# Depthwise convolution on blocks of (row parity, x) with four shifted copies of y

**Trace summary.** The page is one execution under the profiler, slowest core; times in us unless marked ns, Lnnn a source line. Parts: engine busy times, 40 slices in busy tenths (PEclk is TensorE's granted clock), DMA queues, the critical chain, the costliest instruction groups (busy, mean ns, idle before and its releaser), DMA issues.

```text
span 90.4 us, 2470 instructions
## 1 busy us (share of the span) xinstructions
PE 82.8 (92%) x1024; PEld 70.8 (78%) x1024; DVE 45.6 (50%) x157; ACT 41.2 (46%) x143; POOL 29.1 (32%) x37
## 2 busy tenths in 40 slices
PE   4973999989999999999999999979969999999980
PEld 3652897778787887878888787768849999999970
DVE  4125147686566565665747566599981113122120
ACT  4064447567575775757667575720001113122120
POOL 5958779999999940000000000000000000000000
PEclk9999579999999999999999999999999999999999
DMA  1899999818999999999400000000000033033041
GB/s 29 245 278 228 282 232 330 216 45 134 111 106 121 128 123 103 115 123 127 47 0 0 0 0 0 0 0 7 0 0 0 7 116 116 7 123 123 6 171 62
DMA packets 6074, 8.73 MB, mean 97 GB/s; under 512 B 544, under 2 KB 4656, under 8 KB 5872
## 3 DMA queue, kind: packets, MB, share of 16 engines
q1 hardware_dynamic: 5728, 8.11, 50.1%
q0 software_dynamic: 192, 0.37, 1.7%
q10 hardware_dynamic: 144, 0.10, 0.3%
HBM read 6.66 MB, written 1.92 MB: 95 GB/s over the span
## 4 chain that ended last, share of the span: by engine, by line
PE 73%; DVE 13%; DMA 4%; ACT 4%; issue 2%; DVEq 0%; POOLq 0%
PE p_gates L389 13%; PE p_gates L385 10%; PE p_gates L392 10%; DVE y L352 8%; PE p_skip L404 7%; PE p_hT L398 7%; PE p_dw L467 6%; PE p_gates L467 6%; PE p_skip L467 6%; PE p_hT L467 5%; DMA bnv<-in_bn 4%; PE p_hT L399 4%; ACT L260 1%; DVE bias_of L370 1%; DVE h L338 1%
## 5 line engine op out<-in xcount | busy, mean ns | idle before, releaser
L251 POOL MEMSET toep<- 32x5376 f32 x4 | 18.3, 4572 | 0.2
L328 DVE TENSOR_TENSOR prod<-cell 128x96 f32<-128x96 f32 x32 | 8.5, 267 | 18.0 <-ACT cell L265 18.0
L389 PE MATMUL p_gates<-wg,hT 112*128 112x192 f32 x60 | 17.3, 371 | 0.0
L265 ACT ACTIVATE cell<-p_gates 128x192 f32<-128x192 f32 x32 | 10.5, 329 | 14.4 <-PE p_gates L392 14.4
L385 PE MATMUL p_gates<-wg,xa 128*128 128x192 f32 x64 | 16.7, 347 | 0.0
L392 PE MATMUL p_gates<-wg,xr 112*128 112x192 f32 x64 | 15.9, 333 | 0.6 <-DMA wg<-in_w_gates 0.6
L404 PE MATMUL p_skip<-hT,wk 112*128 112x128 f32 x64 | 12.8, 282 | 0.3 <-ACT hT L275 0.2
L392 PEld LDWEIGHTS p_gates<-wg,xr 112*128 112x128 f32 x64 | 11.3, 193 | 1.1 <-DMA xr<-in_x_r 1.1
L398 PE MATMUL p_hT<-ident,h 128*112 128x128 f32 x32 | 10.2, 320 | 2.0 <-DVE h L338 2.0
L344 DVE TENSOR_TENSOR y_rows<-p_skip,xa 128x128 f32<-128x128 f32 x32 | 11.9, 372 | 0.0
L389 PEld LDWEIGHTS p_gates<-wg,hT 112*128 112x128 f32 x60 | 9.5, 197 | 3.1 <-ACT hT L275 0.3
(11 more groups left out here) (57 smaller groups left out, 93.6 us busy)
## 6 DMA issues: line engine op xcount, KB each, us to landing
toep<-table SPq DMA_DIRECT2D x8, 336.0 KB, 15.1
out<-o_rows SPq DMA_DIRECT2D x5, 256.0 KB, 2.1
xa<-in_x_a SPq DMA_DIRECT2D x1, 1024.0 KB, 11.2
xa<-in_x_a SPq DMA_DIRECT2D x1, 512.0 KB, 6.7
xr<-in_x_r SPq DMA_DIRECT2D x1, 512.0 KB, 12.2
table<-parted SPq DMA_DIRECT2D x1, 336.0 KB, 5.5
xa<-in_x_a SPq DMA_DIRECT2D x2, 128.0 KB, 3.1
xa<-in_x_a SPq DMA_DIRECT2D x1, 256.0 KB, 5.0
```

The source lines that it names most:

```text
L251: pool.memset(toep[32 * q:32 * (q + 1), :, 1 - q % 2], 0.0).then_inc(toep_padded, 1)
L265: nc.scalar.activation(cell[s][:, FEAT:], p_gates[s][:, 0:GATES], ACT.Sigmoid).then_inc(acted[s], 1)
L328: nc.vector.tensor_tensor(prod[s][:, :], cell[s][:, 2 * FEAT:4 * FEAT], cell[s][:, 0:2 * FEAT], ALU.mult).then_inc(multiplied[s], 1)
L389: nc.tensor.matmul(p_gates[s][:, 0:GATES], hT[s][:, :], wg[0:KH, 1, :], start=False, stop=False)
```

**Starting point.**

- median of 3 runs: 92.58 us (92.09 to 92.65)
- the profiled execution: 92.25 us, span 90.4 us
- TensorE (PE) busy: 82.8 us, 92%, 1024 records
- VectorE (DVE) busy: 45.6 us, 50%
- ScalarE (ACT) busy: 41.2 us, 46%
- GpSimd (POOL) busy: 29.1 us, 32%
- HBM read, written: 6.66 MB, 1.92 MB
- first and last depthwise matmul start: 67.6 us, 87.5 us
- mean granted TensorE clock: 0.98

**Task.**

```python
def step(carry, h_row):
    _h, c = carry
    s = lax.conv_general_dilated(_h, w1, (1,), ((1, 1),), ...) + h_row
    o, f, i, g = jnp.split(jax.nn.sigmoid(s), 4, axis=1)
    c = f * c + i * g
    _h = o * jnp.tanh(c)
    return ((_h, c), _h)
...
y = x + skip(out_h)                     # 1x1 convolution, masked, plus a bias
out = bn_eval(dwconv(y, w_lk, 1), ...)  # 13x13
for w, r in ((w_b0, 1), (w_b1, 1), (w_b2, 2), (w_b3, 3), (w_b4, 4), (w_b5, 5)):
    out = out + bn_eval(dwconv(y, w, r), ...)   # 5x5, 7x7, 7x7, 3x3, 3x3, 3x3
```

**Modification.** The partitions now hold four blocks of (row parity, x), one in each quadrant of 32; the four copies of y differ in the row pair at which they start. One matmul of 128 x 32 thus sums over eight rows, and two calls (`CALLS`) cover the 13 rows of the kernel: 96 channels x 2 = 192 matmuls in four column tiles, 112 or 128 columns wide. The Toeplitz blocks fill all 128 partitions, come from a larger table in runs of 64 words, and are loaded half by SyncE and half by GpSimd; the zeroing on GpSimd is gone. VectorE turns each pair of rows as soon as it is there, into `turned` (row pairs 0 to 6), and DMAs of SyncE and GpSimd copy it into the four quadrants of `y`. The last row pair is turned into `y` in three pieces for each stream, and three DMAs for each piece, on SyncE and ScalarE, copy it to the other quadrants. The skip matmul and the residual have 96 rows or columns in place of 128. VectorE alone evacuates, and 2 filler matmuls stand before the depthwise stage instead of 14. The host's layout of inputs and output follows.

```diff
-CPQ = C // QUADS
-SPARE = 32 - CPQ
-XH = W // 2
-PB = 2 * H
-ROW = XH * B
+HOMES = C // 32
+RP = H // 2
+REACH = 3
+CALLS = 2
+SLOTS = RP + REACH
+NG = C // QUADS
+PER_HOME = NG // HOMES
 K = 13
-HALVES = 2
-NG = CPQ // HALVES
-NB_OUT = NG * HALVES
-SETS = 4
-STORES = ((0, 2), (2, 4), (4, 6), (6, 8), (8, 10), (10, 11), (11, 12))
-REACH = K // 4
-SHIFTS = (0, -1, 1, -2, 2, -3, 3)
-PITCH = K + 1
-HALF = PITCH // 2
-TROWS = 2 * H
-TABLE = TROWS * PITCH
-WINDOW = H * PITCH
-ABOVE = H - 1 - K // 2
+TAPS = K + 4
+SPAN = 2 * W
+WORDS = 2 * CALLS
+PHASE = 2 * SPAN * WORDS
+TABLE = QUADS * PHASE
+RUN = W * WORDS
+ABOVE = W - 1 - K // 2
+BIAS_ROW = 6
+QUAD_ORDER = (0, 2, 1, 3), (2, 0, 3, 1)
+COPIED = ((0, 2), (2, 4), (4, 6), (6, 7))
+ORDER = ((0, 0), (0, 1), (1, 0), (0, 2), (1, 1), (1, 2))
+BANK = 4
+EVACUATED = ((0, 4), (4, 8), (8, 12), (12, 16), (16, 20), (20, 22), (22, 24))
...
-WARM_HOP = 14
+WARM_HOP = 2
...
-        wk = sb("wk", [KH, 2, 128])
+        wk = sb("wk", [KH, 2, C])
...
-        y_rows = sb("y_rows", [128, STREAMS, XH, BS, 2, H])
-
-        y = sb("y", [128, 32, STREAMS, XH, BS])
+        y_rows = [sb(f"y_rows{s}", [C, 2, PIX]) for s in range(STREAMS)]
+
+        turned = sb("turned", [C, RP - 1, 32, STREAMS, BS])
+
+        y = sb("y", [128, SLOTS, C, STREAMS, BS])
...
-        parted = sb("parted", [C, 2, TROWS, 2, HALF])
-
-        toep = sb("toep", [128, CPQ, 2, WINDOW])
-        o_rows = sb("o_rows", [128, NG, HALVES, ROW])
+        folded = sb("folded", [C, K, TAPS])
+
+        parted = sb("parted", [C, QUADS, 2, SPAN, 2, CALLS])
+
+        toep = sb("toep", [128, C, RUN])
+        o_rows = sb("o_rows", [128, NG, PIX])
...
-        p_out = (p_dw[0], p_hT[0]), (p_dw[1], p_gates[0]), (p_gates[1], p_hT[1]), (p_skip[0], p_skip[1])
+        p_out = p_dw[0], p_dw[1], p_gates[0], p_hT[0], p_gates[1], p_hT[1]
...
+        def load_toep(eng, rp):
+
+            eng.wait_ge(table_stored, 16 * (2 * HOMES - 1))
+            for quad in QUAD_ORDER[rp]:
+                p = 32 * quad + W * rp
+                eng.dma_start(toep[p:p + W], bass.AP(
+                    table.tensor, (QUADS - 1 - quad) * PHASE + rp * SPAN * WORDS,
+                    [[WORDS, W], [TABLE, C], [1, RUN]])).then_inc(toep_loaded[rp], 16)
+
+        def copy_rows(eng, lo, hi, quads):
+
+            for s in range(STREAMS):
+                eng.wait_ge(row_turned[s], hi)
+            for home in range(HOMES):
+                for quad in quads:
+                    k = (quad - home) % QUADS
+                    eng.dma_start(
+                        y[32 * quad:32 * (quad + 1), lo + k:hi + k, 32 * home:32 * (home + 1)].rearrange(
+                            "p r c s b -> p r (c s b)"),
+                        turned[32 * home:32 * (home + 1), lo:hi].rearrange("p r c s b -> p r (c s b)")).then_inc(
+                        y_copied[quads[0] // 2], 16)
+
+        def copy_last(eng, home):
+
+            eng.wait_ge(last_turned[home], STREAMS)
+            for k in range(1, QUADS):
+                quad = (home + k) % QUADS
+                eng.dma_start(
+                    y[32 * quad:32 * (quad + 1), RP - 1 + k, 32 * home:32 * (home + 1)].rearrange(
+                        "p c s b -> p (c s b)"),
+                    y[32 * home:32 * (home + 1), RP - 1, 32 * home:32 * (home + 1)].rearrange(
+                        "p c s b -> p (c s b)")).then_inc(last_copied[home], 16)
...
-            sp.wait_ge(folded_ready, 2)
-            sp.dma_start(table, parted[:, :, :, :, :].rearrange("c x r o e -> c (x r o e)")).then_inc(table_stored, 16)
-            sp.wait_ge(table_stored, 16)
-            for q in range(QUADS):
-                for xp in range(2):
-                    p = 32 * q + H * xp
-                    sp.dma_start(toep[p:p + H, :, q % 2], bass.AP(
-                        table.tensor, (2 * q * CPQ + xp) * TABLE,
-                        [[PITCH, H], [2 * TABLE, CPQ], [1, WINDOW]])).then_inc(toep_loaded, 16)
-
-            for lo, hi in STORES:
-                sp.wait_ge(act_evacuated, hi)
-                sp.wait_ge(dve_evacuated, hi)
+            sp.wait_ge(folded_ready, 4 * CALLS)
+            for home in range(HOMES):
+                rows = slice(32 * home, 32 * (home + 1))
+                for lo, hi, to in ((home, QUADS, 0), (0, home, QUADS - home)):
+                    if hi > lo:
+                        sp.dma_start(table[rows, to * PHASE:(to + hi - lo) * PHASE],
+                                     parted[rows, lo:hi].rearrange("c k r j o a -> c (k r j o a)")).then_inc(
+                            table_stored, 16)
+
+            load_toep(sp, 0)
+            sp.wait_ge(y_padded, 2)
+            for lo, hi in COPIED:
+                copy_rows(sp, lo, hi, (0, 1))
+            for home in (0, 2):
+                copy_last(sp, home)
+
+            for n, (lo, hi) in enumerate(EVACUATED):
+                sp.wait_ge(evacuated, n + 1)
                 sp.dma_start(out[:, lo:hi].rearrange("p g n -> p (g n)"),
-                             o_rows[:, lo:hi].rearrange("p g h n -> p (g h n)")).then_inc(stored, 16)
-            sp.wait_ge(stored, 16 * len(STORES))
+                             o_rows[:, lo:hi].rearrange("p g n -> p (g n)")).then_inc(stored, 16)
+            sp.wait_ge(stored, 16 * len(EVACUATED))
...
-            for xp in range(2):
-                nc.gpsimd.tensor_copy(
-                    parted[:, xp, ABOVE:ABOVE + K].rearrange("c r o e -> c r e o"),
-                    folded[:, :, xp:xp + PITCH].rearrange("c r (e o) -> c r e o", o=2)).then_inc(folded_ready, 1)
-
-
-            pool.wait_ge(folded_ready, 2)
-            for q in range(QUADS):
-                if q:
-                    pool.wait_ge(toep_padded, q)
-                pool.memset(toep[32 * q:32 * (q + 1), :, 1 - q % 2], 0.0).then_inc(toep_padded, 1)
+            for rpo in range(2):
+                for a in range(CALLS):
+                    for rp in range(2):
+                        at = 1 + rp - rpo + 2 * QUADS * a
+                        nc.gpsimd.tensor_copy(
+                            parted[:, :, rp, ABOVE:ABOVE + K, rpo, a],
+                            folded[:, :, at:at + 2 * QUADS - 1:2].rearrange("c x k -> c k x")).then_inc(
+                            folded_ready, 1)
+            for n, lo in enumerate((0, RP)):
+                pool.memset(y[:, lo:lo + REACH], 0.0).then_inc(y_padded, 1)
+            load_toep(pool, 1)
+            pool.wait_ge(y_padded, 2)
+            for lo, hi in COPIED:
+                copy_rows(pool, lo, hi, (2, 3))
...
+            copy_last(act, 1)
...
-                nc.vector.tensor_tensor(
-                    y_rows[:, s, :, :, :, t].rearrange("c x b p -> c x p b"),
-                    p_skip[s][:, 0:PIX].rearrange("c (x p b) -> c x p b", p=2, b=BS),
-                    xa[:, t, s].rearrange("c (x p b) -> c x p b", p=2, b=BS), ALU.add).then_inc(y_ready[s], 1)
-
-            def turn(s):
+                nc.vector.tensor_tensor(y_rows[s][:, t % 2], p_skip[s][0:C, 0:PIX], xa[0:C, t, s], ALU.add).then_inc(
+                    y_ready[s], 1)
+
+            def turn(s, r):
+
+                dve.wait_ge(y_ready[s], 2 * r + 2)
+                nc.vector.transpose(turned[:, r, :, s].rearrange("p c b -> p b c"),
+                                    y_rows[s][:, :, :].rearrange("p r (x b) -> p b (r x)", b=BS)).then_inc(
+                    row_turned[s], 1)
+
+            def turn_last(s):
 
                 dve.wait_ge(y_ready[s], H)
-                nc.vector.transpose(y[:, :, s].rearrange("p i x b -> p (x b) i"),
-                                    y_rows[:, s].rearrange("p x b q t -> p (x b) (q t)")).then_inc(y_turned, 1)
+                for home in range(HOMES):
+                    rows = slice(32 * home, 32 * (home + 1))
+                    nc.vector.transpose(y[rows, RP - 1, rows, s].rearrange("p c b -> p b c"),
+                                        y_rows[s][rows].rearrange("p r (x b) -> p b (r x)", b=BS)).then_inc(
+                        last_turned[home], 1)
...
+                    if t % 2 == 0:
+                        turn(s, t // 2 - 1)
...
-                turn(s)
+                if s == 0:
+                    dve.wait_ge(y_padded, 2)
+                turn_last(s)
 
             dve.wait_ge(bias_ready, 1)
-            for g in range(NG):
-                dve.wait_ge(group_done, g + 1)
-                nc.vector.tensor_scalar(o_rows[:, g, 1], p_out[g % SETS][1][:, g // SETS * ROW:(g // SETS + 1) * ROW],
-                                        bias_g[:, 2 * g + 1:2 * g + 2], None, ALU.add).then_inc(dve_evacuated, 1)
+            for lo, hi in EVACUATED:
+                dve.wait_ge(bank_done, lo // BANK + 1)
+                sums, biases = bass.broadcast_tensor_aps(
+                    p_out[lo // BANK][:, lo % BANK * PIX:(lo % BANK + hi - lo) * PIX].rearrange(
+                        "p (g n) -> p g n", n=PIX),
```

(127 more changed lines are left out.)

**Forecast.** The prediction took recurrence, turning of y on VectorE and depthwise matmuls in series to set the end, then a short evacuation and store: 92.6 - 8.5 - 5 - 0.5 + 2 = 80.6, predicted as 80.5 us, range 76.5 to 88.5.

**Effect.** Run time went up by 7.4%.

The change makes the kernel slower. It takes 100.4 us (median of four runs, 98.64 to 101.39) against 92.36 us before on the same chip; the ratio is 1.074, 95% interval 1.062 to 1.086. The ratio is taken from the two fast ones of the four runs (98.64 and 99.72 us), as the other two, the profiled one among them, were over 1.5% slower than the fastest. The prediction was 80.5 us, with a range of 76.5 to 88.5. The profiled execution took 101.08 us, with a span of 99.3 us.

A forecast was written before the change was run, and what follows sets the result against it.

The forecast's parts named there:

- The depthwise stage: Depthwise matmuls on TensorE: 384 records, four every 0.12 us whatever their width, take 11.5 us, 8.5 less than before.
- The rival forecast that four column tiles: Depthwise matmuls: tiles reading the same 128 partitions do not run side by side, stage stays 20 us, kernel 89; no separate chance.
- The turning of y: VectorE transposes: seven eighths done inside the recurrence, in 256-element pieces of 0.46 us, saving some 5 us at the end.
- The skip matmul: Skip matmul in the recurrence: narrowing from 128 to 96 columns is worth under 1 us; 0.5 us in the sum.
- The last copies: Last copies of y: they hide behind matmuls that don't need them, if they land in 2 to 3 us.
- I add 2 us for this: Toeplitz load growing from 2.7 to 3.1 MB in 256-byte runs, 5.5 MB of y copies queued behind: 2 us added.
- the strongest way to be slower: Short runs under half the old byte rate, TensorE waits 14 us or more, kernel 94 us; slower by over 1%: 0.07.

**Why the prediction was wrong.**

**The main cause.** The new kernel is slower, 100.4 us against 92.4, because TensorE stands idle for 21.4 us, from 63.1 to 84.5 us, behind DMA traffic. That traffic is a Toeplitz load of 3.1 MB that moves at 97 GB/s, with 5.5 MB of copies of y piled up behind it. Two properties of the load make it so, and each costs by itself. Each transfer writes only 16 partitions, and that sets the pace: 98 GB/s with runs of 24 KB, 97 with 256 bytes. And the runs of 256 bytes hold up SyncE's queue. It sends each as a packet of its own, while GpSimd's queue sends 4096 bytes in one, and the DMA engines moved about as many packets from one queue as from the other: from 36 to 44 us 6 GB/s for SyncE's half of the load and 90 for GpSimd's. So SyncE's half was in only at 69.6 us, GpSimd's at 47.9, and SyncE's 24 copies, 2.75 MB, passed behind it, from 66.6 to 84.4 us, at 199 GB/s once they were alone. With the same runs but each transfer spread over all 128 partitions the kernel took 84.0 us; with long runs and still 16 partitions it took 87.2; with both it took 79.2, every copy still in place. Leaving the copies out and keeping the slow loads gave 80.1. The kernels with other loads do not compute the convolution, so these numbers show the cause and not a finished repair.

**The depthwise stage: the number right, in part by luck.** The forecast was 11.5 us for the stage in place of some 20, at 0.12 us for each four matmul records. It took 11.6, but for another reason: a quicker pace and a slower clock cancelled. Four records now take 0.109 us at 128 columns and 0.096 us at 112, and would need 9.8 us in all (48 x 0.109 + 48 x 0.096). Most of the rest is the clock: TensorE had been idle, the granted clock had fallen to 0.50, the lower of its two levels (1.2 GHz), and the first 64 records took 3.26 us where 64 like them took 1.75 at full clock. Before, the pace did not depend on the width; now it does, so what limits the stage has changed. The rival forecast that four column tiles on the same 128 partitions would not run side by side fell with these numbers.

**The turning of y: right, one term mis-sized.** The forecast was that turning the rows of y inside the recurrence saves 5 us; y was ready for TensorE at 63.1 us instead of 67.5, so it saved 4.4. A 256-element piece takes 0.66 us, not the 0.46 of the long transpose's rate.

**The skip matmul: wrong, but small.** The forecast was that narrowing this matmul from 128 to 96 columns saves up to 1 us, and put 0.5 us into its sum. The 96 channels are the stationary operand here; the moving one stays 128 columns wide. The matmul record went from 282 to 279 ns, only the weight load from 195 to 168, and the recurrence did not get shorter.

**The last copies: right in the main.** The forecast had the copies of the last row pair land in 2 to 3 us and hide behind matmuls that don't need them. With wide, long loads they landed in 2.0 to 3.6 us and TensorE waited 0.7 us for them. In the changed kernel they took 5.1 to 9.8 us in the busy queues, but were in before TensorE came to need them.

**The step that failed: "I add 2 us for this".** This is the term for the wait behind the larger load and the copies. The prediction named the load's growth, its short runs and the 5.5 MB behind it, and called a wait of 14 us or more the strongest way to be slower. But it gave that way 7 chances in 100 and the term 2 us, where the wait was 21.4. Rows of the old trace show that there was no slack. The old loads, also of 16 partitions each, moved at 119 GB/s from 30 to 40 us. At that pace 3.15 MB take 26 us, from 21 to 47 us, and the copies must then move 5.5 MB in the 16 us to 63 us: 344 GB/s, more than the 330 of the busiest slice on the old page. At 330 they would be late by under 1 us, though, so these rows show a wait and not its size. The size came from what the prediction did not price. The narrow load kept its pace of about 97 GB/s, and did not fall to under half of the old rate as the rival had it. What fell was SyncE's share of it, to 6 GB/s beside GpSimd's larger packets, so that half of the copies could start only at 66.6 us and then had one queue, at 199 GB/s. With long runs into the same 16 partitions, where that does not happen, the wait was 7.4 us.

What sets the pace of a transfer is its target: into 16 partitions the loads moved 98 GB/s with runs of 24 KB, over 128 partitions 295 with runs of 3 KB and 212 with 256 bytes. The Trainium skill's page "SBUF — State Buffer", section "Door 1: The DMA port swizzle", has the transfer's partitions decide how many of 16 ports it reaches, each worth 27.2 GB/s. By that rule, an estimate from the page's figure, 16 aligned partitions reach four ports, 109 GB/s, and 32 reach eight, 218. The traces agree within about a tenth: 98 GB/s with long runs into 16 partitions, 119 in the old kernel, which is above the estimate, and 199 to 226 for copies into 32 partitions from one queue.

**The order in the queue alone was not it.** With all loads on GpSimd's queue and all copies on SyncE's, no copy stood behind a load, and the kernel took 103.4 us. The copies took turns with the loads there, 37 GB/s beside 79 from 36 to 44 us. The loads lasted until 63.9 us, and the copies that were left passed at 226 GB/s in one queue, where two queues had reached 312. So the order makes SyncE's copies late in the changed kernel, but this other order gained nothing while the loads were narrow. The runs' alignment was not it either: with runs on multiples of 256 bytes the kernel took 99.1 us.

**What stays open.** No run gives both queues packets of the same size with runs of 256 bytes, so how much of the 13.2 us between short and long runs into 16 partitions is the taking of turns is read from the traces and not from a run of its own. Nor is the taking of turns one for one throughout: from 52 to 58 us SyncE's loads moved 1,001 packets beside 357 of GpSimd's copies, and why is not known. The two properties do not add up either: removing the narrow target saves 16.4 us with short runs and 8.0 with long ones. Whether a table can be laid out so that the true Toeplitz blocks come in wide transfers was not tried.

**What to carry to other kernels.**

When a change moves work from a compute engine to DMA, add up all bytes that must land before the stage that needs them, divide by the pace that this kernel's own trace shows for transfers of the same shape (target partitions and run length), and compare with the time that is left; an average over the span hides the shortfall. Do it for each queue: here a queue of 256-byte packets beside one of 4096-byte packets got as many packets and few bytes (6 GB/s beside 90), and all that stood behind it in the queue waited. Spread each transfer over all partitions and cut it along another axis, and keep its runs long: here the two together were worth 21 us at the same bytes. A faster stage is worth nothing until its inputs are there, and the wait also lets TensorE's clock fall, which cost another 1.5 us.

**What the runs showed of the hardware.**

- Loads in transfers into 16 partitions moved 90 to 119 GB/s however long their runs were (24 KB: 98, 896 bytes: 119, 256 bytes: 90 to 118 in stretches of SyncE's loads alone). The same bytes in transfers over 128 partitions moved 212 GB/s with runs of 256 bytes and 295 with 3 KB, loads alone in both: the short runs cost over 128 partitions and not into 16.
- Copies into 32 partitions: 199 to 226 GB/s from one queue, 312 from two queues whose targets lie in different quadrants.
- Two queues with equal loads do not finish together. SyncE's four loads ended at 69.6 us and GpSimd's four of the same size at 47.9, and SyncE's was issued first. SyncE's queue sends runs of 256 bytes in packets of 256 bytes, GpSimd's in packets of 4096. The page "DMA: Bandwidth & Descriptors" of the Trainium skill, section "Queues, rings and completion order", says that a DMA engine takes turns between queues by whole packets. The traces agree: 196 packets beside 202 from 36 to 44 us (6 GB/s beside 90), 229 beside 231 from 32 to 36 us with 128 partitions a load (15 beside 194), and 180 beside 180 from 36 to 44 us with copies in one queue and loads in the other (37 beside 79).
- The transpose on VectorE costs 1.82 ns an element in one piece of 2048 (3.73 us) and 2.6 in pieces of 256 (0.66 us), the same for 32 partitions as for 96.
- Four column tiles of 128x32 in float32 run side by side: 0.109 us for four records of 128 columns.
